# A graph kernel's adjacency build: wide register loads, seven PSUM banks, and two of six products on GpSimd

## The chip, the cores and the metric

The kernel runs on one core of one Trainium2 chip. The metric is device time in microseconds, from the start to the end of one execution. The engines are TensorE (PE, with its weight loads as PEld), VectorE (DVE), ScalarE (ACT), GpSimd (POOL) and SyncE (SP); each has its own instruction stream and its own sequencer, and they meet at semaphores. SP, ACT and POOL also issue DMAs.

## What is computed

A four-layer graph network over 6250 nodes of 128 values and 200000 edges sorted by their destination: an attention layer, a sum over neighbours, a two-step weighted convolution, and a graph attention layer, each on the layer norm of the running x. Layers 0 to 2 gather source rows, weight them per edge and sum them per destination. The core of what they need is this:

```python
sums = segment_sum(weighted, dst)            # layer 0: per-edge weight sigmoid(sum(edge_attr))
agg  = segment_sum(x[src], dst)              # layer 1: weight 1, a count
msg  = x[src] * ew[:, None]                  # layer 2: weight edge_weight
agg  = segment_sum(msg, dst)
```

The kernel turns these three sums into dense products. It first builds, for each of three kinds of weight (a count, edge_weight, the sigmoid), an adjacency matrix over all pairs of destination and source, and then multiplies by it. The last layer, a softmax over the edges of a destination, is done edge by edge in windows.

## The kernel before, in words

The source number is split in a low part (128 values, the partition) and a high part (49 blocks). Two neighbouring destinations form a pair, so the adjacency matrix of a pair is 128 partitions by 98 columns, padded to SEG = 100. Three kinds of weight lie side by side: 300 columns, in one PSUM bank of 512. There are 3136 pairs and 1563 tiles of 128 edges. A step is one tile against one pair; since both are sorted, 4699 steps go through them, rounded up to BSTEPS = 4704. After each step either the tile or the pair moves on.

For one step PE adds up to the bank of the present pair: a one-hot matrix of the low parts (place_hot, 128 edges by 128) times a matrix of 128 edges by the columns (prod). The columns of a count are the one-hot of the high part and the destination's parity; the weighted ones are that one-hot times the edge's weight. For accuracy each of the two weights is split in three bf16 parts, so there are six weighted products (2 x PARTS) of 98 columns. PE streams the first part of both weights with the count (300 columns, line 1051) and then twice 200 columns (line 1055). Ahead of each step it clears the next pair's bank by a matmul with zeros over two columns (line 1044). ACT copies the bank of the pair before to SBUF (line 895); SP stores every round of ROUND = 16 such slots to the three adj matrices in HBM (line 561). Which bank a step uses and into which slot its copy goes is known only at run time: PE and ACT load these numbers from bank_rows into registers, four values at a time (lines 1036, 1039, 882 and 885).

DVE makes prod and place_hot for BATCH = 8 steps at a time into one of two buffers (make_steps): the one-hot of the high part (line 1500), that of the low part (1501), the parity (1502), then four multiplications, one for each two steps, with all six weighted products (1507). The per-edge numbers are gathered by POOL in chunks of CHUNK = 128 steps (line 729), shifted by DVE, turned by PE (turn_step_rows, line 1024), cast by ACT (take_tab) and split by DVE (split_parts). The loops of PE, ACT, DVE and SP have a body of PER_LOOP = 2 chunks, 256 steps, and run LOOPS = 18 times.

The order is set by counters. `step_added` counts PE's steps, `pair_copied` ACT's copies, `batch_ready` DVE's batches. PE's clearing matmul of step j waits for copy j - 2; ACT's copy j waits for step j - 1 and for copy j - 1; DVE's batch i waits for PE's batch i - 2; SP waits for 16 copies and for the round before to have landed; ACT waits for the round of the same half of evac, two rounds ago. POOL has no arithmetic in the build.

After the build three layers read the adjacency back and multiply (4200 to about 6500 us), and the windows of the last layer follow (to the end).

Of the kernel before, what the change touches and what calls it, by code (L numbers as in the profile page):

```python
# [5 lines left out]
P = 128  # L6
# [8 lines left out]
TCOLS = -(-TILES // P)  # L15
# [14 lines left out]
NSEG = 3  # L30
ROUND = 16
BATCH = 8
CHUNK = P
# [5 lines left out]
LOOPS = (BCHUNKS - 1) // PER_LOOP  # L39
assert LOOPS * PER_LOOP == BCHUNKS - 1  # L40
BANK = 512
BANKS = 4
SLOTS = PAIRS + 2 * ROUND
FIELDS = 5
F_LO, F_Q, F_DST, F_W, F_SIG = range(FIELDS)
PLAIN = 3
PARTS = 3
TAB_FIELDS = PLAIN + 2 * PARTS
COUNTED, WEIGHTED, SIGMOID = range(NSEG)
# [48 lines left out]
def build(nc, x, src, dst, edge_attr, edge_weight, w, out):  # L98
    ctx = ExitStack()
    with ctx:  # L100
# [12 lines left out]
        bank_rows_d = dram("bank_rows_d", [KINDS, BCOLS], I32)  # L113
# [42 lines left out]
        step_no = sb("step_no", [P, BCHUNKS])  # L156
        step_row = sb("step_row", [P, CHUNK])
# [6 lines left out]
        step_t = sb("step_t", [P, BCHUNKS])  # L164
        step_t_i = sb("step_t_i", [P, BCHUNKS], I32)
        step_off = sb("step_off", [P, 2, BCHUNKS])
        bank_rows = sb("bank_rows", [1, PER_LOOP, KINDS, CHUNK], I32)

# [26 lines left out]
        def carve(base):  # L195
# [16 lines left out]
        pair_row_i = piece(KINDS * CHUNK)[0:BCHUNKS, :].bitcast(I32).rearrange("p (i s) -> p i s", i=KINDS)  # L212

        piece = carve(arena)
        evac = [piece(NSEG * ROUND * SEG).rearrange("p (w c) -> p w c", w=NSEG) for _ in range(2)]
        prod = [piece(BATCH * (1 + 2 * PARTS) * SEG // 2).bitcast(BF16).rearrange("p (q c s) -> p q c s", q=BATCH // 2, s=2) for _ in range(2)]
        place_hot = [piece(BATCH * P // 2).bitcast(BF16).rearrange("p (q c s) -> p q c s", q=BATCH // 2, s=2) for _ in range(2)]
        step_stage = [piece(FIELDS * P).rearrange("p (k e) -> p k e", k=FIELDS) for _ in range(2)]
        step_tab = [piece(TAB_FIELDS * P // 2).bitcast(BF16).rearrange("p (k s) -> p k s", k=TAB_FIELDS) for _ in range(2)]
        iota_b = piece(P).bitcast(BF16).rearrange("p (c s) -> p c s", s=2)  # L220
        step_rest = piece(2 * P).rearrange("p (k s) -> p k s", k=2)
# [36 lines left out]
        win_step = bank_rows[:, :, :, :].rearrange("p a k s -> p (a k s)")[:, 0:DEPTH * STEP_KINDS * WIN]\  # L258
            .rearrange("p (i k s) -> p i k s", i=DEPTH, k=STEP_KINDS)
# [6 lines left out]
        ps_tab = [psum[:, 4 * BANK:4 * BANK + PLAIN * P], psum[:, 5 * BANK:5 * BANK + 2 * P]]  # L266
# [49 lines left out]
        batch_ready = sem("batch_ready")  # L316
        step_added = sem("step_added")
# [92 lines left out]
        ADDED0, COPIED0, SUMMED0, YT0, DONE0 = ROUND, 2, CRING, CRING, 1  # L410
# [61 lines left out]
        TAB_LOADS = 7  # L472

# [14 lines left out]
        def _(sp):  # L488
# [42 lines left out]
            def load_banks(c, slot):  # L531

                sp.dma_start(bank_rows[:, slot, :, :],
                             bank_rows_d.rearrange("(a k) s -> a k s", a=1)[:, :, bass.ds(c * CHUNK, CHUNK)])\
                    .then_inc(bank_rows_loaded, 16)
# [7 lines left out]
            def store_rounds(k, n):  # L543

                base = []
                for q in range(0, n, 4):
# [6 lines left out]
                    for r in range(q, q + m):  # L553
# [6 lines left out]
                        for i in range(NSEG):  # L560
                            sp.dma_start(adj[i].rearrange("p (s c) -> p s c", c=SEG)[:, bass.ds(base[r], ROUND), :]
                                         .rearrange("p s c -> p (s c)"), evac[half][:, i, :]).then_inc(pairs_stored[half], 16)
                        if r == 0 and not isinstance(k, int):
                            load_banks(k * PER_LOOP + 1, 1)
# [5 lines left out]
            store_rounds(LOOPS, BROUNDS - LOOPS * PER_LOOP * CHUNK // ROUND)  # L570
# [92 lines left out]
        def _(pool):  # L663
# [10 lines left out]
            pool.iota(step_no[:, :], [[P, BCHUNKS]], base=0, channel_multiplier=1,  # L674
# [30 lines left out]
            pool.dma_start(bank_rows_d.rearrange("k (c p) -> c k p", p=CHUNK), pair_row_i[:, :, :]).then_inc(bank_rows_stored, 16)  # L705
# [20 lines left out]
            for c in range(BCHUNKS):  # L726
                if c >= 2:
# [3 lines left out]
                    .then_inc(step_rows_landed[c % 2], 16)  # L731

# [63 lines left out]
        def _(act):  # L796
# [70 lines left out]
            def take_tab(c, slot):  # L867

                act.wait_ge(step_rows_turned, c + 1)
                act.copy(step_tab[slot][:, PLAIN:PLAIN + 2, :], ps_tab[1].rearrange("p (k s) -> p k s", k=2))  # L870
                act.copy(step_tab[slot][:, 0:PLAIN, :], ps_tab[0].rearrange("p (k s) -> p k s", k=PLAIN)).then_inc(step_tab_ready, 1)

            def copy_pairs(k, n):


                for j in range(n):
# [4 lines left out]
                    if j % 4 == 0:  # L881
                        _, bank = nc.values_load_multi_w_load_instructions(  # L882
                            bank_rows[0:1, slot, R_PREV, at:at + 4], engines=ACT_ONLY, min_val=0, max_val=(BANKS - 1) * BANK,
                            skip_runtime_bounds_check_because="a bank is one of BANKS by construction")
                        _, place = nc.values_load_multi_w_load_instructions(  # L885
                            bank_rows[0:1, slot, R_PLACE, at:at + 4], engines=ACT_ONLY, min_val=0, max_val=(ROUND - 1) * SEG,
                            skip_runtime_bounds_check_because="a round passes fewer than ROUND pairs by construction")
                    half = j // ROUND % 2
                    if j % ROUND == 0:
                        act.wait_ge(pairs_stored[half], k * (16 * NSEG * PER_LOOP * CHUNK // ROUND // 2)  # L890
                                    + 16 * NSEG * (j // ROUND // 2 + 1))
# [1031 lines left out]
```

## Time and profile before

| | us |
|---|---|
| median of 3 runs | 9645.09 (9630.77 to 9679.83) |
| the profiled execution | 9633.83 |
| its span, first to last instruction | 9631.6 |
| PE busy in the span | 6961.4 (72%) |
| DVE busy | 3768.2 (39%) |
| ACT busy | 2679.1 (28%) |
| POOL busy | 1790.9 (19%) |

Busy time is time in which an engine executes; register, branch, semaphore and DMA-issuing instructions of the sequencers are not counted in it. A line's idle time is that of its engine just ahead of it, with what ended it. "Issue" is idle time that no semaphore explains. Times in the trace count from the start of the span.

### The profile page before, as it was taken

The numbers are of one execution on the slowest core, as the hardware profiler recorded it, in microseconds if no ns is written. First come the engines' busy times: TensorE is split into PE (matmuls) and PEld (weight loads), VectorE is DVE, ScalarE is ACT, GpSimd is POOL, SyncE is SP. The second block draws the span as 40 slices with busy tenths as digits, with TensorE's granted clock in tenths as the row PEclk, the third lists the DMA queues.
The fourth block names the chain that finished last, engine by engine and source line by source line (L and its number), as shares of the span: only waits on it lengthen the run. The fifth ranks groups of instructions, "written<-read, shape, count | busy, mean of one in ns | idle before, by whom it ended". The sixth has DMA issues, their size and how long they took to land.

```text
span 9631.6 us, 177080 instructions
## 1 busy us (share of the span) xinstructions
PE 6961.4 (72%) x48287; PEld 5460.6 (57%) x48287; DVE 3768.2 (39%) x7389; ACT 2679.1 (28%) x7276; POOL 1790.9 (19%) x1742
## 2 busy tenths in 40 slices
PE   2777777777777777789999999994255556555556
PEld 1444444455444544489999999994133334333334
DVE  6666565665666565632211111112122322222223
ACT  2444444444444444511111000001011111111112
POOL 1000000000000000000000000004655666565550
PEclk8667766666667666789999999996566666666667
DMA  5444444444444444476667666761111111111110
GB/s 186 188 182 187 187 188 179 187 190 186 181 186 188 189 186 181 188 269 261 261 274 279 278 274 278 280 274 42 46 42 43 44 44 45 42 44 44 42 41 19
DMA packets 261153, 1547.23 MB, mean 161 GB/s; under 512 B 56005, under 2 KB 86805, under 8 KB 233680
## 3 DMA queue, kind: packets, MB, share of 16 engines
q1 hardware_dynamic: 201528, 1406.81, 37.2%
q0 software_dynamic: 58704, 129.89, 5.0%
q8 instruction: 396, 6.49, 0.3%
q14 instruction: 395, 3.24, 0.1%
q10 hardware_dynamic: 130, 0.80, 0.0%
HBM read 795.79 MB, written 743.11 MB: 160 GB/s over the span
## 4 chain that ended last, share of the span: by engine, by line
PE 62%; issue 17%; ACT 7%; another core or an unknown queue 6%; ACTq 3%; DVE 3%; DMA 1%; POOL 0%; SPq 0%; DVEq 0%; POOLq 0%
PE psum L1090 23%; PE psum L1051 11%; PE psum L1055 11%; PE psum L1279 7%; ACT field L895 6%; PE psum L1257 5%; PE psum L1044 2%; ACT field L986 1%; ACTq L885 1%; PE psum L1277 1%; ACTq L895 1%; ACTq L882 0%; PE psum L1156 0%; DMA field<-in_edge_attr 0%
## 5 line engine op out<-in xcount | busy, mean ns | idle before, releaser
L895 ACT COPY field<-psum x4704 | 1922.5, 409 | 2039.8 <-PE psum L1055 1000.7
L1090 PE MATMUL psum<-field 128*128 128x128 f32 x19208 | 2256.8, 277 | 25.7 <-issue 22.9
L1090 PEld LDWEIGHTS psum<-field 128*128 128x128 f32 x19208 | 2233.5, 189 | 26.6 <-issue 26.6
L1055 PE MATMUL psum<-field 128*128 128x200 bf16 x9408 | 2183.0, 326 | 0.0
L785 POOL DMA_INDIRECT field<-head_table,cmp x1563 | 1613.9, 1033 | 1090.0 <-issue 452.0
L1051 PE MATMUL psum<-field 128*128 128x300 bf16 x4704 | 1769.1, 376 | 30.7 <-DVE field L1507 6.3
L1507 DVE TENSOR_TENSOR field<-field 128x1176 bf16<-128x1176 bf16 x2352 | 1651.7, 765 | 0.0
L1044 PE MATMUL psum<-zero_b 128*128 128x2 bf16 x4704 | 896.5, 191 | 993.1 <-issue 637.0
L1044 PEld LDWEIGHTS psum<-zero_b 128*128 128x128 bf16 x4704 | 564.9, 120 | 1572.1 <-issue 1443.0
L1055 PEld LDWEIGHTS psum<-field 128*128 128x128 bf16 x9408 | 964.9, 115 | 298.2 <-issue 3.3
L986 ACT COPY field<-psum x1611 | 432.0, 268 | 1976.1 <-PE psum L1279 920.6
L1500 DVE TENSOR_TENSOR field<-field 128x784 bf16<-128x784 bf16 x588 | 334.1, 568 | 1555.9 <-PE psum L1055 1554.6
L1277 PE MATMUL psum<-zero_b 128*128 128x2 bf16 x1611 | 292.2, 181 | 880.0 <-ACT field L986 501.0
L1279 PE MATMUL psum<-field,params 128*128 x3222 | 862.8, 391 | 2.2 <-issue 0.2
L1854 DVE TENSOR_TENSOR params<-iota,cmp 128x1024 f32<-128x1024 f32 x202 | 247.2, 1224 | 1435.8 <-PE psum L1279 1178.7
L1277 PEld LDWEIGHTS psum<-zero_b 128*128 128x128 bf16 x1611 | 174.9, 109 | 1053.2 <-issue 1039.2
L729 POOL DMA_INDIRECT field<-tile_rows,step_t_i x37 | 47.7, 1290 | 3656.4 <-PE psum L1024 3610.2
L1279 PEld LDWEIGHTS psum<-field,params 128*128 128x128 f32 x3222 | 625.9, 242 | 68.3 <-issue 2.0
L1051 PEld LDWEIGHTS psum<-field 128*128 128x128 bf16 x4704 | 567.7, 121 | 155.4 <-issue 22.2
L1257 PE MATMUL psum<-field,cmp 128*1 128x132 f32 x3126 | 568.4, 356 | 63.0 <-DVE field L1851 35.1
L935 ACT COPY work<-psum 128x128 f32<-128x128 f32 x196 | 52.3, 267 | 1547.8 <-PE psum L1130 1547.8
L1257 PEld LDWEIGHTS psum<-field,cmp 128*1 128x1 f32 x3126 | 313.1, 105 | 285.7 <-issue 56.3
(282 smaller groups left out, 2941.8 us busy)
## 6 DMA issues: line engine op xcount, KB each, us to landing
adj<-field SPq DMA_DIRECT2D x882, 800.0 KB, 5.0
field<-adj SPq DMA_DIRECT2D x196, 3200.0 KB, 10.0
field<-head_table,cmp POOLq DMA_INDIRECT x1563
field<-in_edge_attr SPq DMA_DIRECT2D x4, 3072.0 KB, 27.3
head_table<-field SPq DMA_DIRECT2D x7, 476.0 KB
tile_rows<-field SPq DMA_DIRECT2D x1, 3328.0 KB, 19.7
right_edges<-zeros SPq DMA_DIRECT2D x1, 3328.0 KB, 19.8
place_rows<-right_edges SPq DMA_DIRECT2D x25, 128.0 KB
```

The source lines that it names most:

```text
L785: pool.indirect_dma_start(out=rows3[:, (i * WIN + t) * ROW3:(i * WIN + t + 1) * ROW3], out_offset=None, in_=head_table, in_offset=bass.Ind ...
L895: act.copy(evac[half][:, :, bass.ds(place[j % 4], SEG)], banks[:, bass.ds(bank[j % 4], NSEG * SEG)].rearrange("p (w c) -> p w c", w=NSEG)) ...
L986: act.copy(AGGX[:, bass.ds(at[j % 4], AGG_W)], banks[:, bass.ds(bank[j % 4], AGG_W)]).then_inc(block_copied, 1)
L1044: pe.matmul(banks[:, bass.ds(after[j % 4], 2)], zero_b[:, :], zero_b[:, 0:2], start=True, stop=True, skip_group_check=True)
L1051: pe.matmul(banks[:, bass.ds(cur[j % 4], NSEG * SEG)], hot, pr[:, 0:NSEG * SEG], start=False, stop=True, skip_group_check=True)
L1055: mm = pe.matmul(banks[:, SEG:][:, bass.ds(cur[j % 4], 2 * SEG)], hot, pr[:, col0:col0 + 2 * SEG], start=False, stop=True, skip_group_chec ...
L1090: mm = pe.matmul(ps_y[slot][:, 0:D], source[:, hi, :], adj_in[slot][:, :, 2 * hi:2 * hi + 2], start=(hi == 0), stop=(hi == NB - 1))
L1257: mm = pe.matmul(ps_seam[0:1, 0:AGG_W], win_tab[:, i, T_CARRY, e:e + 1], rows[:, i * WIN + e, :, 0:DH3 + 1], start=(e == 0), stop=(e == ti ...
L1277: pe.matmul(banks[:, bass.ds(after[j % 4], 2)], zero_b[:, :], zero_b[:, 0:2], start=True, stop=True, skip_group_check=True)
L1279: pe.matmul(banks[:, bass.ds(cur[j % 4], AGG_W)], hot3[:, t // SUB % HOTS, j % SUB, :], rows3[:, bass.ds(row[j % 4], ROW3)].rearrange("p ( ...
L1500: dve.tensor_tensor(first, counting(HI2), per_step(F_Q, HI2), ALU.is_equal).then_inc(group_hot, 1)
L1507: ins = dve.tensor_tensor(parts, first[:, q, :, :].rearrange("p (a c) s -> p a c s", a=1) .to_broadcast([P, 2 * PARTS, HI2, 2]), tab[:, PL ...
```

## The change

- Register loads take 16 values, once a round, from a table laid out by round (`bank_rows_d` and `bank_rows`).
- The build uses BUILD_BANKS = 7 banks in place of 4; the bank number, pair modulo 7, is made on DVE ahead of the build by a multiplication and a shift. The turned per-edge numbers (ps_tab) move to the eighth bank, so CHUNK becomes 64 and a loop body 128 steps, with 36 loops and a tail of 96 steps.
- The columns of prod are put in another order (the third parts, the second parts, the first parts, the count), so that PE's three matmuls of a step all write from the same first column.
- A copy of ACT that repeats a pair (no new pair has begun) goes to one of DUMPS = 4 slots that are not stored. ACT waits only at every second step, for the copy three before it; PE's clearing matmul waits only at every second step, for copies further back.
- Of the six weighted products, the two of the third part (columns 0 to 199) are made by POOL, as two tensor_tensor a batch over all 8 steps; DVE's four multiplications then have four products each. PE waits for `thirds_ready` as well as `batch_ready`. POOL waits for DVE's first one-hot of the batch (`group_hot`) and has the gathers of later chunks between its batches.

The core of the diff:

```diff
-CHUNK = P
+CHUNK = 64
...
-LOOPS = (BCHUNKS - 1) // PER_LOOP
+LOOPS = BSTEPS // (PER_LOOP * CHUNK)
+TAIL_STEPS = BSTEPS - LOOPS * PER_LOOP * CHUNK
...
+BUILD_BANKS = 7
+DUMPS = 4
+EVAC_SLOTS = 2 * ROUND + DUMPS
...
-        ADDED0, COPIED0, SUMMED0, YT0, DONE0 = ROUND, 2, CRING, CRING, 1
+        ADDED0, COPIED0, SUMMED0, YT0, DONE0 = ROUND, BUILD_BANKS - 3, CRING, CRING, 1
...
-            for c in range(BCHUNKS):
+
+            def gather_steps(c):
+
                 if c >= 2:
                     pool.wait_ge(step_rows_turned, c - 1)
                 pool.indirect_dma_start(out=step_stage[c % 2].rearrange("p k e -> p (k e)"), out_offset=None,
                                         in_=tile_rows, in_offset=bass.IndirectOffsetOnAxis(ap=step_t_i[:, c:c + 1], axis=0))\
                     .then_inc(step_rows_landed[c % 2], 16)
+
+            for c in range(3):
+                gather_steps(c)
+            pool.wait_ge(banks_cleared, 1)
+            for b in range(BSTEPS // BATCH):
+                c, at = b * BATCH // CHUNK, b * BATCH % CHUNK
+                pool.wait_ge(group_hot, b + 1)
+                first = prod[b % 2][:, :, COUNT_AT:COUNT_AT + HI2, :]
+                for part in range(2):
+                    ins = pool.tensor_tensor(prod[b % 2][:, :, part * SEG:part * SEG + HI2, :], first,
+                                             step_tab[c % 2][:, part, at:at + BATCH].rearrange("p (q a s) -> p q a s", a=1, s=2)
+                                             .to_broadcast([P, BATCH // 2, HI2, 2]), ALU.mult)
+                ins.then_inc(thirds_ready, 1)
+                if at == CHUNK * 3 // 4 and c + 3 < BCHUNKS:
+                    gather_steps(c + 3)
...
-                    if j % 4 == 0:
-                        _, bank = nc.values_load_multi_w_load_instructions(
-                            bank_rows[0:1, slot, R_PREV, at:at + 4], engines=ACT_ONLY, min_val=0, max_val=(BANKS - 1) * BANK,
...
                     if j % ROUND == 0:
+                        q = at // ROUND
+                        _, bank = nc.values_load_multi_w_load_instructions(
+                            bank_rows[0:1, slot, q, R_PREV, :], engines=ACT_ONLY, min_val=0, max_val=(BUILD_BANKS - 1) * BANK,
...
-                    act.wait_ge(step_added, k * (PER_LOOP * CHUNK) + (j + ADDED0))
-                    act.wait_ge(pair_copied, k * (PER_LOOP * CHUNK) + (j + COPIED0))
-                    act.copy(evac[half][:, :, bass.ds(place[j % 4], SEG)],
...
+                    if j % 2 == 0:
+                        act.wait_ge(step_added, k * (PER_LOOP * CHUNK) + (j + 1 + ADDED0))
+                        act.wait_ge(pair_copied, k * (PER_LOOP * CHUNK) + (j - 2 + COPIED0))
+                    act.copy(evac[:, :, bass.ds(place[j % ROUND], SEG)],
...
-                    pe.wait_ge(pair_copied, k * (PER_LOOP * CHUNK) + (j - 1 + COPIED0))
-                    pe.matmul(banks[:, bass.ds(after[j % 4], 2)], zero_b[:, :], zero_b[:, 0:2], start=True, stop=True,
+                    if j % 2 == 0:
+                        pe.wait_ge(pair_copied, k * (PER_LOOP * CHUNK) + (j + 4 - BUILD_BANKS + COPIED0))
+                    pe.matmul(build_banks[:, bass.ds(after[j % ROUND], 2)], zero_b[:, :], zero_b[:, 0:2], start=True, stop=True,
                               skip_group_check=True)
                     if j % BATCH == 0:
+                        pe.wait_ge(thirds_ready, k * (PER_LOOP * CHUNK // BATCH) + (j // BATCH + 1))
+                        pe.sem_inc(chunk_open, 1)
                         pe.wait_ge(batch_ready, k * (PER_LOOP * CHUNK // BATCH) + (j // BATCH + 1))
...
-                    pe.matmul(banks[:, bass.ds(cur[j % 4], NSEG * SEG)], hot, pr[:, 0:NSEG * SEG],
-                              start=False, stop=True, skip_group_check=True)
-                    for part in range(1, PARTS):
-                        col0 = (1 + 2 * part) * SEG
-                        mm = pe.matmul(banks[:, SEG:][:, bass.ds(cur[j % 4], 2 * SEG)], hot, pr[:, col0:col0 + 2 * SEG],
+                    for part in range(PARTS):
+                        first, end = (PARTS - 1 - part) * 2 * SEG, (PARTS - part) * 2 * SEG + (SEG if part == 0 else 0)
+                        mm = pe.matmul(build_banks[:, bass.ds(cur[j % ROUND], end - first)], hot, pr[:, first:end],
                                        start=False, stop=True, skip_group_check=True)
...
-                        parts = pr[:, q, SEG:, :].rearrange("p (k c) s -> p k c s", c=SEG)[:, :, 0:HI2, :]
+                        parts = pr[:, q, 2 * SEG:COUNT_AT, :].rearrange("p (k c) s -> p k c s", c=SEG)[:, :, 0:HI2, :]
...
-                                                .to_broadcast([P, 2 * PARTS, HI2, 2]),
-                                                tab[:, PLAIN:, s0:s0 + 2].rearrange("p k (a s) -> p k a s", a=1)
+                                                .to_broadcast([P, VALUES - 2, HI2, 2]),
+                                                tab[:, 2:VALUES, s0:s0 + 2].rearrange("p k (a s) -> p k a s", a=1)
```

## Rows read from the trace of the kernel before

**Rows 1.** The page's first line: the span.
```profile
span 9631.6 us, 177080 instructions
```
**Rows 2.** Windows: length, busy time by engine (instructions), granted clock, DMA share, GB/s.
```profile
148.00:4129.00 3981.00, 2958.23 (x18996) 1953.15 (x18996) 2407.20 (x4342) 1941.56 (x4776) 45.71 (x35) 0.69 0.47 186
4200.00:6600.00 2400.00, 2359.49 (x20292) 2351.56 (x20291) 415.81 (x1584) 227.67 (x747) 3.77 (x4) 0.99 0.66 263
2000.00:2006.80 6.80, 5.89 (x35) 4.14 (x36) 3.97 (x7) 3.65 (x9) 0.00 (x0) 0.50 0.18 72
2006.80:2013.60 6.80, 4.62 (x35) 2.55 (x33) 3.97 (x7) 3.27 (x8) 0.00 (x0) 1.00 0.77 313
2008.50:2009.50 1.00, 1.00 (x8) 0.62 (x8) 1.00 (x2) 0.70 (x2) 0.00 (x0) 1.00 1.00 410
```
**Rows 3.** Waits, 148 to 4129 us: who <- for whom, total us, times, longest.
```profile
DVE field L1500 <- PE psum L1055: 1554.6, 577, 9.7
PEld psum L1044 <- issue: 1442.6, 1486, 7.5
```
**Rows 4.** Groups by line, 148 to 4129 us: busy us, mean ns, idle before.
```profile
L895 ACT COPY field<-psum x4704 | 1922.5, 409 | 2039.8 <-PE psum L1055 1000.7 <-issue 636.7 <-ACT field L895 393.1
L1507 DVE TENSOR_TENSOR field<-field 128x1176 bf16<-128x1176 bf16 x2352 | 1651.7, 765 | 0.0
```
**Rows 5.** Timeline of PE and ACT in the build: start, duration, line, idle before.
```profile
2002.41 0.21 PE L1044 MATMUL psum<-zero_b 128*128 128x2 bf16 x1
2003.02 0.21 PE L1044 MATMUL psum<-zero_b 128*128 128x2 bf16 x1
...
2003.98 0.41 ACT L895 COPY field<-psum  x1 [0.20 <-PE psum L1055]
2004.89 0.41 ACT L895 COPY field<-psum  x1 [0.51 <-PE psum L1055]
...
2098.96 0.16 PE L1044 MATMUL psum<-zero_b 128*128 128x2 bf16 x1
...
2099.30 0.16 PE L1044 MATMUL psum<-zero_b 128*128 128x2 bf16 x1
...
2105.03 0.18 PE L1044 MATMUL psum<-zero_b 128*128 128x2 bf16 x1 [5.18 <-issue]
```
**Rows 6.** One line's instructions: register loads, ns least/median/most; second row one load.
```profile
L1036 PEldq TENSOR_LOAD <-bank_rows x1176: 327/335/1502, 145.7 to 4125.4; - x196
...
L882 ACTq TENSOR_LOAD <-bank_rows x1: 925/925/925, 2009.8 to 2009.8; - x1
```
**Rows 7.** The same view: PE's loop branches of the build, windows and layers.
```profile
L1064 PEldq COMPARE_BRANCH  x18: 79/4586/5042, 363.4 to 4051.6; - x18
...
L1283 PEldq COMPARE_BRANCH  x8: 79/3540/4077, 7228.5 to 9527.4; - x8
...
L462 PEldq COMPARE_BRANCH  x60: 76/208/240, 4238.1 to 6521.1; - x60
```
**Rows 8.** Timeline of ACT at 6550 us: seven activations in a row.
```profile
6550.75 2.80 ACT L811 ACTIVATE field<-X,small  x7 [0.73 <-DVEq L1740]
```
**Rows 9.** Timeline of DVE, one batch of the build.
```profile
2000.95 0.57 DVE L1500 TENSOR_TENSOR field<-field 128x784 bf16<-128x784 bf16 x1 [3.18 <-PE psum L1055]
2001.43 0.68 DVE L1501 TENSOR_TENSOR field<-field 128x1024 bf16<-128x1024 bf16 x1
...
2002.11 2.81 DVE L1507 TENSOR_TENSOR field<-field 128x1176 bf16<-128x1176 bf16 x4
```
**Rows 10.** Groups by line of POOL over the span.
```profile
L729 POOL DMA_INDIRECT field<-tile_rows,step_t_i x37 | 47.7, 1290 | 3656.4 <-PE psum L1024 3610.2 <-DMA tile_rows<-field 45.9 <-issue 0.3
...
L664 POOL MEMSET work<- 128x1664 int32 x1 | 1.5, 1484 | 0.3 <-POOLq L1915 0.3
...
L665 POOL MEMSET zeros<- 128x416 f32 x1 | 0.4, 444 | 0.0
```
**Rows 11.** Timeline of SP: the three stores of a round.
```profile
2007.72 1.77 SPq L561 DMA_DIRECT2D adj<-field  x3
```

More of the change, by code:

```diff
@@ L38 @@
 PER_LOOP = 2
-LOOPS = (BCHUNKS - 1) // PER_LOOP
-assert LOOPS * PER_LOOP == BCHUNKS - 1
+LOOPS = BSTEPS // (PER_LOOP * CHUNK)
+TAIL_STEPS = BSTEPS - LOOPS * PER_LOOP * CHUNK
+assert CHUNK < TAIL_STEPS and BCHUNKS == LOOPS * PER_LOOP + 2
 BANK = 512
 BANKS = 4
+BUILD_BANKS = 7
+DUMPS = 4
+EVAC_SLOTS = 2 * ROUND + DUMPS
+MOD_MUL, MOD_SHIFT = 2341, 14
+assert all((g * MOD_MUL >> MOD_SHIFT) == g // BUILD_BANKS for g in range(BCOLS + BUILD_BANKS)) and BCOLS * MOD_MUL < 2 ** 24
 SLOTS = PAIRS + 2 * ROUND
@@ L45 @@
 F_LO, F_Q, F_DST, F_W, F_SIG = range(FIELDS)
-PLAIN = 3
+TAB_ORDER = (F_W, F_SIG, F_LO, F_Q, F_DST)
 PARTS = 3
-TAB_FIELDS = PLAIN + 2 * PARTS
-COUNTED, WEIGHTED, SIGMOID = range(NSEG)
+VALUES = 2 * PARTS
+TAB_FIELDS = VALUES + 3
+B_LO, B_Q, B_DST = range(VALUES, TAB_FIELDS)
+WEIGHTED, SIGMOID, COUNTED = range(NSEG)
+COUNT_AT, PARITY_AT = VALUES * SEG, (VALUES - 1) * SEG + HI2
 KINDS = 4
@@ L316, in build @@
         batch_ready = sem("batch_ready")
+        thirds_ready = sem("thirds_ready")
         step_added = sem("step_added")
@@ L472, in build @@
         TAB_LOADS = 7
+        CONSTS = 13
         def span_of(a, w, n):
@@ L561, in store_rounds @@
                             sp.dma_start(adj[i].rearrange("p (s c) -> p s c", c=SEG)[:, bass.ds(base[r], ROUND), :]
-                                         .rearrange("p s c -> p (s c)"), evac[half][:, i, :]).then_inc(pairs_stored[half], 16)
-                        if r == 0 and not isinstance(k, int):
+                                         .rearrange("p s c -> p (s c)"),
+                                         evac[:, i, half * ROUND * SEG:(half + 1) * ROUND * SEG]).then_inc(pairs_stored[half], 16)
+                        if r == 0:
                             load_banks(k * PER_LOOP + 1, 1)
@@ L888, in copy_pairs @@
                     half = j // ROUND % 2
                     if j % ROUND == 0:
+                        q = at // ROUND
+                        _, bank = nc.values_load_multi_w_load_instructions(
+                            bank_rows[0:1, slot, q, R_PREV, :], engines=ACT_ONLY, min_val=0, max_val=(BUILD_BANKS - 1) * BANK,
+                            skip_runtime_bounds_check_because="a bank is one of BUILD_BANKS by construction")
+                        _, place = nc.values_load_multi_w_load_instructions(
+                            bank_rows[0:1, slot, q, R_PLACE, :], engines=ACT_ONLY, min_val=0, max_val=(EVAC_SLOTS - 1) * SEG,
+                            skip_runtime_bounds_check_because="a round passes fewer than ROUND pairs by construction")
@@ L898, in copy_pairs @@
+                    if at == CHUNK * 3 // 4 and not (isinstance(k, int) and slot == 1):
                         take_tab(k * PER_LOOP + slot + 1, (slot + 1) % 2)
@@ L1062, in _ @@
             pe.wait_ge(banks_cleared, 1)
-            pe.matmul(banks[:, 0:2], zero_b[:, :], zero_b[:, 0:2], start=True, stop=True, skip_group_check=True)
+            pe.matmul(build_banks[:, 0:2], zero_b[:, :], zero_b[:, 0:2], start=True, stop=True, skip_group_check=True)
             with pe.Fori(0, LOOPS) as k:
                 add_steps(k, PER_LOOP * CHUNK)
-            add_steps(LOOPS, BSTEPS - LOOPS * PER_LOOP * CHUNK)
+            add_steps(LOOPS, TAIL_STEPS)
             pe.wait_ge(loaded_w, 16 * WLOADS)
@@ new lines, in step_index @@
+                c.then(dve.memset(in_rounds(flag_rows)[:, :, 0], 0.0))
+                c.then(dve.tensor_tensor(in_rounds(t), in_rounds(g),
+                                         in_rounds(g)[:, :, 0:1].to_broadcast([BCHUNKS, CHUNK // ROUND, ROUND]), ALU.subtract))
+                c.then(dve.tensor_tensor(t, t, half_row[:, :], ALU.add))
+                c.then(dve.tensor_tensor(g, dump_row[:, :], t, ALU.subtract))
+                c.then(dve.tensor_tensor(g, g, flag_rows[:, :], ALU.mult))
@@ L1417, in step_index @@
+                c.then(dve.tensor_tensor(t, t, g, ALU.add))
+                c.then(dve.tensor_scalar(g_i[:, :, R_PLACE, :], in_rounds(t), float(SEG), None, ALU.mult))
                 dve.sem_inc(bank_rows_ready, 1)
```

148 lines of the change are left out of this document (79 added, 69 removed).

## The prediction

> **What bounds the kernel now.** I read the span first [rows 1], then the windows by stage [rows 2]: the build of the pair rows, from 148 to 4129 us, takes 3981 us and is the only stage that the change touches beyond a little setup. The reader is to see that no engine fills it: PE is busy for 2958 us, DVE for 2407, ACT for 1942, POOL for 46, and the DMA share is 0.47. The build has 588 batches of 8 steps, so 6.77 us a batch.
>
> Next come the costliest lines and the waits of that stretch. DVE sits idle for 1555 us waiting for PE's last product [rows 3], ACT for 1001 us waiting for PE [rows 4], and the weight loads of the clearing matmul start late by 1443 us of "issue" [rows 3], which is time of PE's sequencer. The bound is therefore the chain of PE and ACT around their sequencers. The timeline shows its links [rows 5]. At 1.2 GHz two clearing matmuls stand 0.61 us apart, which is the matmuls themselves; at 2.4 GHz, with nothing to wait for, 0.34 us (2098.96 to 2099.30). ACT's copies keep 0.61 us from each other, of which 0.41 is the copy and 0.20 the wait, and 0.91 us (2003.98 to 2004.89) where a register load lies between. A load of 4 values takes 0.33 us, and up to 1.5 [rows 6]; the 0.925 us one of ACT [rows 6] fell into the stretch in which the stores to adj kept all DMA engines busy at 410 GB/s [rows 2]. There are two such loads every 4 steps on either engine. The last row of rows 5 is PE after its loop branch: 5.18 us idle; the branch itself takes 4.6 us, 17 times (the 18th falls through) [rows 7]. Without 17 times 5.2 us (88 us) a batch is (3981 - 88) / 588 = 6.62 us.
>
> **The change part by part, in rounds of 16 steps (2 batches; 13.2 us now).**
>
> *PE.* It streams the same 702 columns a step. Loads: 2 of 16 values in place of 8 of 4. No row shows one of 16: at the least it costs what one of 4 does (0.33), at the most four of them (1.32); I take the middle, 0.83, since the loads move to the start of a round, where the stores of the last round are still ahead or over. One address computation in place of two for the products, and the wait for ACT's copies only every second step, leave a step between 0.34 us and the 0.48 to 0.61 that copies now impose; I take 0.40. At 2.4 GHz a round is 16 x 0.40 + 2 x 0.83 = 8.1 us (6.1 to 9.0 by the ends of the load). At 1.2 GHz it is 16 x 0.61 + 1.1 (a part of the loads hides under queued matmuls) = 10.9 us. Which of the two: in the half-clock stretch of rows 2 PE was busy for 5.89 of 6.8 us and was then granted 2.4 GHz; in that stretch, with the stores' loads in it, for 4.62 of 6.8 us, and over the whole build the mean is 0.69; the stage after the build keeps PE busy throughout at 0.99 [rows 2]. With the holes of the loads gone PE comes closer to that stage. I take two thirds of the rounds at 2.4 GHz: 9.0 us a round, 4.5 us a batch.
>
> *ACT.* With seven banks and dump slots a copy waits for the copy two before it, not for the last. Seven independent activations take 2.80 us, 0.387 us from start to start for a duration of 0.478 [rows 8]; the same overlap of 0.09 makes 0.32 us of the 0.409 us copy [rows 4]. A round is 16 x 0.32 to 0.41 and two loads, 5.8 to 9.2 us; it stays under PE, whose own loads lie beside ACT's since PE may now be three to four copies ahead.
>
> *DVE.* A batch runs from 2000.95 to 2004.92, 3.97 us [rows 9]. Its four products start (2.81 - 0.765) / 3 = 0.68 us apart [rows 4, 9]; with 784 in place of 1176 elements they take the 0.48 us of the first comparison, also 784 elements. So 3.97 - 4 x 0.20 = 3.17 us a batch. This is behind PE already, so it gains nothing by itself.
>
> *GpSimd.* New: two products of 784 elements a batch between DVE's first comparison and PE, which now waits for thirds_ready too, with all its matmuls and the next transposes queued behind that wait. No GpSimd arithmetic is in the trace. From the two memsets, (1484 - 444) / (1664 - 416) = 0.83 ns an element [rows 10]: one pass over the data is 0.65 us and 0.1 to start, three passes (two operands read, one written, never at once) 3 x 0.65 + 0.1 = 2.05 us. I take 1.4, two passes. POOL also gets 74 gathers of 64 rows in place of 37, one every 8 batches at 1.29 us [rows 10], 0.16 us a batch; these stand in one queue with the products. Together 3.0 us a batch (1.7 to 4.3), under PE's 4.5. The loop through the two buffers (first comparison 0.48, products 2.8, PE's batch 4.5, hand-offs 0.4) is 8.2 us for two batches, 4.1 each: under 4.5 too, but close, so I add 0.25 us for hand-offs: 4.75 us a batch.
>
> *Stores.* A round writes 3 x 800 KB; at 410 GB/s [rows 2] that is 6.0 us, and the three issues of a round take 1.77 us [rows 11], of which about 1 us is ahead of the data. A round of 9.5 us covers 7.0; were the rest at once, 7.0 us a round would be the floor.
>
> *Loop.* 128 steps in place of 256, so 35 branches that jump back in place of 17. The one with a body of 192 smaller steps takes 3.5 us, that of the layers with three blocks 0.21 [rows 7]; half of the present body is nearer to the first. I take 4.5 us with the restart: 158 us (7 to 180).
>
> *Setup and chunk work.* Some twenty more small DVE instructions ahead of the build, each below the 0.57 us of one with 784 elements [rows 9]: 0 to 11 us, I take 3. Twice the transposes, table copies and splits at half the size: about nothing; DVE's and ACT's idle time hides them, and uncovered they are a few tenths of a us every 8 batches.
>
> Sum: 588 x 4.75 + 158 + 3 = 2954 us in place of 3981, 1027 us less. The profiled execution has 9633.83 us (2 us around its span), 0.1% under the median of 9645.09: 9634 - 1027 = **8607 us**, and I forecast 8610.
>
> **The rivals.**
>
> *DVE and GpSimd take turns.* Both read two SBUF tensors. Nothing in the trace shows two such instructions at once: in the build POOL only gathers. If one holds the other off, a batch is 3.17 + 2 x 1.4 + 0.2 = 6.2 us; a branch of PE then partly hides (3 us left): 588 x 6.2 + 105 = 3751, and **9404 us**. With cheap products (0.75) it is 4.9 us a batch and hardly differs from the forecast.
>
> *The same, dear: the slower side.* At 2.05 us a product a batch is 7.5 us, 588 x 7.5 + 50 = 4460, and 10113 us. It decides from the point where 588 x P + 105 = 3981, P = 6.59: a product of (6.59 - 3.17 - 0.2) / 2 = 1.6 us. I price this rival between that point and the bound, at 1.83: 3.17 + 3.66 + 0.2 = 7.03 us a batch, 588 x 7.03 + 105 = 4239 us, **9892 us**. For it speaks that three passes are within the bounds; against it that 1.6 is over the middle of them and that PE's batch would have to hide wholly under the pair.
> The Trainium skill states this rule (SBUF — State Buffer, Who interferes with whom): a DVE instruction with two SBUF inputs and a GpSimd instruction that reads SBUF exclude each other for a whole instruction. Its GPSIMD Engine Reference (Performance versus the Vector engine) measures 4497 ns for a two-input product of 2048 elements; by that, 784 would be an estimated 1.72 us, and the sum by both pages some 9780 us. No run here shows either yet.
>
> *The clock stays at 1.2 GHz.* Then PE is 10.9 to 11.5 us a round, 5.6 a batch: 588 x 5.6 + 158 = 3451, **9104 us**. For it: the build's mean of 0.69 [rows 2]; against it the busy stage at 0.99.
>
> *The change gives less than it says:* 16-value loads at 1.32 or more, met by stores as the 0.925 us one was. A round is then 9.0 + 3 = 12 us, 6.0 a batch, 9340 us.
>
> **How the numbers follow.** Engines beside each other as summed (8250 to 8900): 0.50. Turns at a middling price (8900 to 9580): 0.16. Clock (8950 to 9300): 0.10. Loads (9000 to 9580): 0.04. Turns at a price about the break-even (9586 to 9682): 0.05. Dear turns, slower: 0.15. The range reaches from the store floor and cheap loads, 8250, to 9600; above it lies about 0.18. A change over 0.5% is about what a measurement of this kernel can tell from none; so faster 0.80, same 0.05, slower 0.15.
>
> **What would show it.** Right: batches near 4.75 us, the granted clock of the build over 0.8, register loads two in 16 steps, and PE as the one that DVE waits for. GpSimd's products show their price directly. DVE products that last longer than 0.57 us while POOL works, or POOL products that last as long as a DVE instruction and their own time, mean turns. Branches on PE of 0.2 us would give back some 140 us. Wrong at large: PE waiting for thirds_ready in every batch.

## The result, and the profile after

The changed kernel takes 9329.54 us (median of 9 runs, 9250.94 to 9367.3) beside 9645.27 us of the kernel before: a ratio of 0.9661 [0.9631, 0.969]. That is 316 us less, where the forecast had 1027 us less. The time lies inside the range, at its far end, and next to the 9404 us of the rival "DVE and GpSimd take turns". The range held only because it was drawn wide enough to take in the rivals.

The page of the kernel after, first its span and busy lines, then the costliest groups that bear on the build (busy us, mean ns of one, idle before and its releaser):

```profile
span 9333.2 us, 165535 instructions
...
PE 6356.0 (68%) x48472; PEld 5281.9 (57%) x48472; DVE 4665.7 (50%) x7623; ACT 2414.0 (26%) x7276; POOL 4180.5 (45%) x2958
...
L766 POOL TENSOR_TENSOR field<-field 128x784 bf16<-128x784 bf16 x1176 | 2375.4, 2041 | 1191.2 <-DVE field L1553 1191.2
...
L1560 DVE TENSOR_TENSOR field<-field 128x784 bf16<-128x784 bf16 x2352 | 1804.0, 825 | 0.0
...
L1555 DVE TENSOR_TENSOR field<-field 128x16 bf16<-128x16 bf16 x588 | 749.9, 1275 | 0.0
L1553 DVE TENSOR_TENSOR field<-field 128x784 bf16<-128x784 bf16 x588 | 342.7, 583 | 354.1 <-PE psum L1100 344.1
```

DVE was to lose work, and its busy time rose from 3768 to 4666 us. Its four products have 784 elements in place of 1176, and take 825 ns on average in place of 765 [rows 4]. The oddest line is L1555: a comparison of 16 elements for each partition takes 1275 ns. The first one-hot (L1553), 49 times as large, takes 583.

The windows of the build and of the three layers after it (columns as in rows 2):

```profile
148.00:3800.00 3652.00, 2359.78 (x19135) 1772.12 (x19134) 3289.49 (x4554) 1670.57 (x4764) 2449.53 (x1247) 0.77 0.50 201
...
3900.00:6300.00 2400.00, 2352.60 (x20234) 2345.13 (x20233) 417.28 (x1577) 230.03 (x744) 21.64 (x20) 0.99 0.66 261
```

One line's instructions (count, ns least/median/most, first and last start): the copies of ACT, the first and the last of which mark the build:

```profile
L936 ACT COPY field<-psum x4704: 409/414/478, 157.1 to 3807.4; - x196
```

From the first copy to the last are 3650 us, 6.21 us for each of the 588 batches. The rest of the span is 5683 us, against 5651 before (9631.6 less 3981 [rows 2]): but for some 30 us, what changed is the build. DVE is now busy for 3289 of 3652 us, 90%; before it was 2407 of 3981 [rows 2]. PE fell from 2958 to 2360 us and its clock rose from 0.69 to 0.77, so PE's part of the change came, and had nowhere to go.

The waits between 300 and 3500 us (who <- for whom: us, times, longest):

```profile
ACT field L936 <- PE psum L1100: 1409.1, 1135, 7.0
...
DVE field L1553 <- PE psum L1100: 304.7, 133, 8.2
PE psum L1100 <- DVE field L1560: 302.7, 283, 2.5
PE psum L1100 <- POOL field L766: 241.1, 64, 6.7
```

DVE's wait for PE was 1555 us [rows 3]; it is 305 us in this stretch, and 344 in the whole build (L1553 in the first rows above). PE waits for GpSimd only 64 times, 241 us, at places shown below. GpSimd's products cost their time inside DVE's instructions, where no wait shows them. The timeline of DVE and GpSimd (start, duration, engine and line) has the mechanism, in the batch from 2007.57 us:

```profile
2001.91 0.55 DVE L1553 TENSOR_TENSOR field<-field 128x784 bf16<-128x784 bf16 x1
...
2007.57 0.55 DVE L1553 TENSOR_TENSOR field<-field 128x784 bf16<-128x784 bf16 x1
...
2008.04 0.68 DVE L1554 TENSOR_TENSOR field<-field 128x1024 bf16<-128x1024 bf16 x1
...
2008.20 3.73 POOL L766 TENSOR_TENSOR field<-field 128x784 bf16<-128x784 bf16 x2 [1.93 <-DVE field L1553]
...
2008.64 1.45 DVE L1555 TENSOR_TENSOR field<-field 128x16 bf16<-128x16 bf16 x1
...
2010.02 3.28 DVE L1560 TENSOR_TENSOR field<-field 128x784 bf16<-128x784 bf16 x4
```

GpSimd's first product starts beside DVE's second one-hot and, by the times, gets on when that ends. The 16-element comparison, next on DVE, then lasts 1.45 us. The second product holds the second of the four multiplications, merged in the last row, in the same way: it starts at 2010.50 us and lasts 1.85 us, where the others take 0.55. One line's instructions (ns least/median/most) give the price of a turn, in which DVE stands while a product of GpSimd runs:

```profile
L1555 DVE TENSOR_TENSOR field<-field x588: 149/1453/1491, 151.3 to 3799.6; 128x16 bf16<-128x16 bf16 x196
...
L1560 DVE TENSOR_TENSOR field<-field x2352: 548/555/1855, 152.7 to 3803.7; 128x784 bf16<-128x784 bf16 x196
...
L766 POOL TENSOR_TENSOR field<-field x1176: 1487/1887/6932, 150.9 to 3801.0; 128x784 bf16<-128x784 bf16 x196
```

1453 - 149 = 1304 ns for the first product. For the second, the four multiplications take 3.28 us where nothing holds them 1.98 (below): 1.30 us again. Two turns add 2.60 us to a batch that DVE does in 3.06 us alone (next fence): 5.66 us, which is the distance of the two first one-hots above (2001.91 to 2007.57) and of some 220 of the 587 in the build.

About once in eight batches, after the shift of a chunk's numbers, it goes the other way. The timeline of DVE and GpSimd at such a place:

```profile
1262.10 0.55 DVE L1553 TENSOR_TENSOR field<-field 128x784 bf16<-128x784 bf16 x1
...
1262.72 11.28 POOL L766 TENSOR_TENSOR field<-field 128x784 bf16<-128x784 bf16 x4 [2.32 <-DVE field L1553]
...
1263.17 0.15 DVE L1555 TENSOR_TENSOR field<-field 128x16 bf16<-128x16 bf16 x1
1263.25 1.98 DVE L1560 TENSOR_TENSOR field<-field 128x784 bf16<-128x784 bf16 x4
1265.16 0.55 DVE L1553 TENSOR_TENSOR field<-field 128x784 bf16<-128x784 bf16 x1
```

Here DVE runs two batches without a stop, 3.06 us from one first one-hot to the next, and a product of GpSimd takes as much as 6.9 us (the most of L766), in place of 1.5 to 1.9. PE then waits for GpSimd: its 64 waits, of up to 6.7 us, fit the number and the length of these places. It begins with the batch behind the shift every time; why it goes the other way there is not shown, as DVE has no idle time ahead of its first one-hot at 2007.57 us either. With these places, DVE's work for each chunk and the waits for PE that are left, the mean of a batch is 6.21 us and not 5.66.

### The profile page after: what moved, and what is told of

It is laid out like the page before. It is cut to its first block, busy times and chain, and to the rows that moved or that the text cites. A ratio compares the mean times of both kernels' runs of the same rounds, so it can differ in the third digit from the quotient of the medians.

```text
span 9333.2 us, 165535 instructions
## 1 busy us (share of the span) xinstructions
PE 6356.0 (68%) x48472; PEld 5281.9 (57%) x48472; DVE 4665.7 (50%) x7623; ACT 2414.0 (26%) x7276; POOL 4180.5 (45%) x2958
## 4 chain that ended last, share of the span: by engine, by line
PE 47%; DVE 21%; issue 15%; another core or an unknown queue 7%; POOL 4%; ACTq 3%; ACT 2%; DMA 1%; DVEq 0%; SPq 0%; POOLq 0%
PE psum L1135 24%; DVE field L1560 10%; PE psum L1324 8%; PE psum L1100 7%; DVE field L1555 5%; PE psum L1302 5%; POOL field L766 4%; ACTq L923 2%; DVE field L1553 1%; ACT field L1027 1%; PE psum L1322 1%; ACTq L926 1%; ACT field L936 1%; DVE field L1554 1%
## 5 line engine op out<-in xcount | busy, mean ns | idle before, releaser
L766 POOL TENSOR_TENSOR field<-field 128x784 bf16<-128x784 bf16 x1176 | 2375.4, 2041 | 1191.2 <-DVE field L1553 1191.2
L1100 PE MATMUL psum<-field 128*128 128x200 bf16 (+1 forms) x14112 | 2256.9, 317 | 651.6 <-DVE field L1560 352.5
L936 ACT COPY field<-psum x4704 | 1659.5, 415 | 1983.8 <-PE psum L1100 1624.8
L1100 PEld LDWEIGHTS psum<-field 128*128 128x128 bf16 x14112 | 1226.0, 112 | 1067.3 <-issue 716.3
L1560 DVE TENSOR_TENSOR field<-field 128x784 bf16<-128x784 bf16 x2352 | 1804.0, 825 | 0.0
L1089 PE MATMUL psum<-zero_b 128*128 128x2 bf16 x4704 | 860.6, 183 | 636.8 <-issue 391.9
L1027 ACT COPY field<-psum x1611 | 433.6, 269 | 1993.6 <-PE psum L1324 922.4
L1322 PE MATMUL psum<-zero_b 128*128 128x2 bf16 x1611 | 293.2, 182 | 913.1 <-ACT field L1027 537.3
L1555 DVE TENSOR_TENSOR field<-field 128x16 bf16<-128x16 bf16 x588 | 749.9, 1275 | 0.0
L1553 DVE TENSOR_TENSOR field<-field 128x784 bf16<-128x784 bf16 x588 | 342.7, 583 | 354.1 <-PE psum L1100 344.1
L1554 DVE TENSOR_TENSOR field<-field 128x1024 bf16<-128x1024 bf16 x588 | 463.4, 788 | 0.0
```

Of the source, the lines that this page charges most:

```text
L766: ins = pool.tensor_tensor(prod[b % 2][:, :, part * SEG:part * SEG + HI2, :], first, step_tab[c % 2][:, part, at:at + BATCH].rearrange("p ...
L936: act.copy(evac[:, :, bass.ds(place[j % ROUND], SEG)], build_banks[:, bass.ds(bank[j % ROUND], NSEG * SEG)].rearrange("p (w c) -> p w c", ...
L1089: pe.matmul(build_banks[:, bass.ds(after[j % ROUND], 2)], zero_b[:, :], zero_b[:, 0:2], start=True, stop=True, skip_group_check=True)
L1100: mm = pe.matmul(build_banks[:, bass.ds(cur[j % ROUND], end - first)], hot, pr[:, first:end], start=False, stop=True, skip_group_check=True)
L1322: pe.matmul(banks[:, bass.ds(after[j % 4], 2)], zero_b[:, :], zero_b[:, 0:2], start=True, stop=True, skip_group_check=True)
L1554: dve.tensor_tensor(hot, counting(P), per_step(B_LO, P), ALU.is_equal)
```

## The experiments

The theory at this point: the split between DVE and GpSimd costs time, as they take turns, and the rest of the change gives what the forecast had. The rival: the split is cheap, and the loads or the loop gave less than thought.

**1. All six products on DVE.** The changed kernel without the split; GpSimd only gathers.

```diff
-                for part in range(2):
-                    ins = pool.tensor_tensor(prod[b % 2][:, :, part * SEG:part * SEG + HI2, :], first,
...
-                        pe.wait_ge(thirds_ready, k * (PER_LOOP * CHUNK // BATCH) + (j // BATCH + 1))
...
-                        parts = pr[:, q, 2 * SEG:COUNT_AT, :]
+                        parts = pr[:, q, 0 * SEG:COUNT_AT, :]
```

> The changed kernel with all six products back on DVE; POOL only gathers, and PE no longer waits for thirds_ready. Theory (DVE and GpSimd take turns): in the changed kernel a 16-element comparison of DVE lasts 1.45 us in place of 0.15 and a batch 5.66 us, because POOL's two products of 1.87 us hold DVE off. Without them the comparison is back at about 0.16 us, DVE needs 3.97 us a batch and the batches come down to 4.3 to 4.9 us: the build, 3650 us in the changed kernel, takes 2550 to 2950, the kernel 8250 to 8650. Rival (the products relieved DVE, and the register loads, now 1.1 us for 16 values, or the loop through the two buffers set the pace): DVE has 0.8 us more a batch to do, and the time is 9300 to 9800.

Measured: 8575.06 us, ratio 0.8897 [0.8869, 0.8925]. The window of its build (columns as in rows 2):

```profile
148.00:3100.00 2952.00, 2155.30 (x19535) 1688.68 (x19536) 2432.37 (x4622) 1669.74 (x4794) 101.41 (x81) 0.85 0.64 256
```

One line's instructions, ACT's copies and DVE's small comparison:

```profile
L930 ACT COPY field<-psum x4704: 409/414/481, 156.1 to 3029.5; - x196
...
L1547 DVE TENSOR_TENSOR field<-field x588: 151/161/169, 152.1 to 3022.0; 128x16 bf16<-128x16 bf16 x196
```

DVE's products on its page (busy us, mean ns of one, idle before):

```profile
L1552 DVE TENSOR_TENSOR field<-field 128x1176 bf16<-128x1176 bf16 x2352 | 1651.8, 766 | 0.0
```

Two waits of its build (us, times, longest):

```profile
DVE field L1545 <- PE psum L1092: 455.9, 256, 7.0
ACT field L930 <- issue: 281.2, 35, 8.1
```

The comparison takes 161 ns again, the products 766, and DVE again waits for PE. The build is 2873 us, 4.89 us a batch, and the split costs 755 us by the medians (9330 - 8575), 8.6% by the two ratios (0.9661 / 0.8897). The theory holds. Everything but the split is worth 1082 us (9657 of the kernel before, on the same chip, less 8575).

**2. The split alone, on the kernel before.**

```diff
+            for b in range(BSTEPS // BATCH):
...
+                for part in range(2):
+                    col0 = (5 + part) * SEG
+                    ins = pool.tensor_tensor(prod[b % 2][:, :, col0:col0 + HI2, :], first,
...
+                        pe.wait_ge(thirds_ready, k * (PER_LOOP * CHUNK // BATCH) + (j // BATCH + 1))
...
-                        parts = pr[:, q, SEG:, :]
+                        parts = pr[:, q, SEG:5 * SEG, :]
```

> The kernel before with one part of the change alone: the two products of the third parts on POOL, four left on DVE, PE waits for both. Banks, loads of 4 values and chunks of 128 stay. Theory (turns): a batch is a little over DVE's 3.17 us and POOL's 3.75 us less their overlap, 5.7 to 6.9 us on the side of DVE and POOL against 6.62 before; with the loads' holes on PE added it is not hidden: 1 to 6% slower than before, 9740 to 10220. Rival (POOL works beside DVE): DVE was not the bound, so nothing changes, 9600 to 9700.

Measured: 9692.06 us, 1.0031 [1.0009, 1.0052]. By its time the rival's band is right, by its rows the turns are there. One line's instructions:

```profile
L743 POOL TENSOR_TENSOR field<-field x1176: 1801/1887/3323, 155.5 to 4157.1; 128x784 bf16<-128x784 bf16 x196
...
L1521 DVE TENSOR_TENSOR field<-field x588: 1450/1458/1477, 155.9 to 4155.7; 128x16 bf16<-128x16 bf16 x196
```

And DVE's wait for PE in the build:

```profile
DVE field L1519 <- PE psum L1074: 563.1, 477, 6.4
```

All 588 small comparisons are held, none is shorter than 1450 ns. DVE's wait for PE falls from 1555 us [rows 3] to 563: DVE pays the turns out of the time in which it waited anyway, under the 6.8 us batch that PE and ACT set. The same turns that cost 755 us in the fast build cost 0.3% here. My expectation for this run left that cover out.

**3. One product on GpSimd, five on DVE.**

```diff
-                for part in range(2):
+                for part in range(1):
...
-                        parts = pr[:, q, 2 * SEG:COUNT_AT, :]
+                        parts = pr[:, q, 1 * SEG:COUNT_AT, :]
```

> The changed kernel with one product on POOL and five on DVE. Theory (turns): each product on POOL costs a batch its 1.87 us and spares DVE 0.4; with one, DVE and POOL have 3.57 + 1.87 us less what overlaps, 4.6 to 5.2 us a batch, about half way to the kernel without any: 8600 to 9050. Rival (two buffers and loads): 9250 to 9450, as POOL was not the bound.

Measured: 8945.19 us, 0.9275 [0.9252, 0.9298]: half way, 370 us over experiment 1 and 384 us under the changed kernel. One line's instructions:

```profile
L1555 DVE TENSOR_TENSOR field<-field x588: 148/1459/1489, 152.0 to 3383.4; 128x16 bf16<-128x16 bf16 x196
...
L1560 DVE TENSOR_TENSOR field<-field x2352: 649/657/664, 153.4 to 3386.5; 128x980 bf16<-128x980 bf16 x196
```

With one product of GpSimd there is one turn: the small comparison is held, and the multiplications (at most 664 ns) never are. Each product moved to GpSimd takes 4 x 0.11 = 0.44 us of a batch from DVE (766 - 657 ns four times) and gives it 1.30 us of standing.

**4. GpSimd writes, but reads nothing.** Six products on DVE as in experiment 1; GpSimd fills a scratch tile of 3584 values a partition in each batch (but the last four), and PE waits for it as for the products.

```diff
-                    ins = pool.tensor_tensor(prod[b % 2][:, :, part * SEG:part * SEG + HI2, :], first,
...
+                    pool.memset(work[:, :, :], 0.0).then_inc(thirds_ready, 1)
```

> The changed kernel with all six products on DVE; POOL fills a part of work, which nothing reads then, once in each batch but the last four (3584 values a partition; by the two memsets of the trace before about 3.1 us), and PE waits for that as it does for the products. POOL is busy about as long as with the two products, but reads nothing. Theory (two instructions that both read SBUF hold each other off; a rule that the Trainium skill states in SBUF — State Buffer, Who interferes with whom, and that frees a GpSimd instruction which only writes): DVE's 16-element comparison stays near 0.16 us and its products near 0.77 us, and the time is within 2% of the 8575 us of the kernel with all six products on DVE and an idle POOL. Rival (any work of POOL holds DVE off): a batch of 3.97 + 3.1 us, 9700 to 10000.

Measured: 8697.39 us, 0.8991 [0.897, 0.9012], by the ratios 1.1% over experiment 1. One line's instructions:

```profile
L1555 DVE TENSOR_TENSOR field<-field x588: 148/163/173, 152.3 to 3145.0; 128x16 bf16<-128x16 bf16 x196
...
L767 POOL MEMSET work<- x584: 3084/3087/3113, 151.9 to 3127.5; 128x3584 f32 x195
...
L1528 DVE CAST field<-field x74: 227/942/946, 150.1 to 3131.1; 128x128 bf16<-128x128 f32 x74
```

GpSimd is nearly as busy as with two products (3.09 us a batch; two show 3.73), the semaphore and PE's wait for it are there, and DVE's two-input instructions run as if alone. So neither GpSimd's busy time nor the new semaphore explains the loss by itself. What is left is what a product has and this memset lacks: that GpSimd reads from SBUF, beside a DVE instruction with two inputs. (It also computes, and it writes into the buffer that DVE works on; these runs do not part the three.) One thing is held, the first cast of a chunk (942 in place of 227 ns), 74 times: 53 us at most. Where the rest of the 1.1% goes was not followed.

By the Trainium skill (SBUF — State Buffer, Who interferes with whom) a DVE instruction with two SBUF inputs contends with a GpSimd instruction that reads SBUF and not with one that only writes, and a cast can enter a mode that contends with GpSimd at large. The traces agree: 1453 ns beside reading products, 163 ns beside a memset, and 942 ns for the cast. The page's rule is narrower than the expectation has it: two instructions that both read SBUF are not enough, DVE's must have two inputs there or run in such a mode. By the Trainium skill's GPSIMD Engine Reference (Performance versus the Vector engine), which has 4497 ns for an fp32 add of 2048 elements, a product was an estimated 1.72 us; the rows have 1.49 at the least, 1.89 in the median with the waiting for its turn, and 1.30 as what DVE stands.

**5. Experiment 1 with loop bodies of 256 steps**, as in the kernel before. The edit beside `PER_LOOP` only keeps the two buffers of a chunk.

```diff
-PER_LOOP = 2
+PER_LOOP = 4
```

> The kernel with all six products on DVE, with loop bodies of 4 chunks, 256 steps, in place of 2. With 128 steps PE's branch back takes 0.21 us, with 256 steps in the kernel before 4.6 us. Theory (it is the length of the body that makes the branch dear): the branch is back at 3.5 to 5 us, 17 times, 75 us on PE; the batch after a loop's start, which is 10.9 us now in place of about 4.5 because ACT's first loads there meet the stores, comes half as often. The two nearly cancel: 8480 to 8640. Rival (the branch is cheap for another reason, as the address computations): 0.21 us, and 8420 to 8480.

Measured: 8557.58 us, 0.8848 [0.8827, 0.8868]: the best of all, and hardly to be told from experiment 1 (0.2% by the medians, 0.6% by the ratios). PE's loop branch in experiment 1 (count, ns least/median/most):

```profile
L1101 PEldq COMPARE_BRANCH  x36: 76/208/252, 227.0 to 2974.9; - x36
```

And the same here:

```profile
L1099 PEldq COMPARE_BRANCH  x18: 79/3773/4332, 301.8 to 2971.0; - x18
```

The body's length makes the branch dear, as expected, and it makes hardly a difference to the time. Where the branch is cheap, ACT stands at the loop's start: 281.2 / 35 = 8.0 us each time (the "issue" of experiment 1). At an ordinary round its hole is some 2.3 us, as the timeline of ACT in experiment 1 shows (the last column; the first row is a loop's start):

```profile
1492.29 1.35 ACT L930 COPY field<-psum  x4 [8.04 <-issue]
...
1501.93 5.58 ACT L930 COPY field<-psum  x16 [2.20 <-PE psum L1092]
...
1509.89 0.72 ACT L930 COPY field<-psum  x2 [2.38 <-PE psum L1092]
```

The starts thus cost an estimated 35 x 5.7 = 200 us at most. In such a hole lies ACT's first register load of the loop (ns least/median/most):

```profile
L917 ACTq TENSOR_LOAD <-step_words x294: 1004/1016/3581, 149.4 to 3020.0; - x147
```

At each of the 35 starts this load takes about 3.5 us (3.47 in the hole of the first row above), and the other 259 take 1.0; why is not shown. With the long body there are half as many starts, with a branch of 3.8 us and a hole of up to 10.5 us on ACT in each, and the two about balance. That ACT's hole is what the time goes to was not tested by itself.

**6. The kernel before with 16-value loads**, and nothing else.

```diff
-                    if j % 4 == 0:
+                    if j % ROUND == 0:
...
-                            bank_rows[0:1, slot, R_CUR, at:at + 4], engines=PE_ONLY,
+                            bank_rows[0:1, slot, R_CUR, at:at + ROUND], engines=PE_ONLY,
```

> The kernel before with loads of 16 values, one pair of loads a round on PE and on ACT in place of four pairs; all else as before, four banks too. In the changed kernel such a load takes 1.1 us on PE and 1.0 to 1.7 on ACT, so a round has 2.2 us of loads on PE in place of 8 x 0.54 = 4.3. Theory (the chain of the sequencers bounds the kernel before, so what the loads give back is gained): up to 2.1 us a round, 294 rounds, 617 us: 9000 to 9250. Rival (the copies of ACT and the wait for each other bound it, whatever the loads): 9550 to 9700.

Measured: 9543.73 us, 0.9862 [0.9836, 0.9888]: the theory fell, and the time lies just under the rival's band: the loads alone give 1.4%. ACT's timeline:

```profile
2003.12 0.41 ACT L895 COPY field<-psum  x1 [0.19 <-PE psum L1055]
2003.72 0.41 ACT L895 COPY field<-psum  x1 [0.19 <-PE psum L1055]
2004.32 0.41 ACT L895 COPY field<-psum  x1 [0.19 <-ACT field L895]
```

A register load of PE and one of ACT (ns least/median/most):

```profile
L1036 PEldq TENSOR_LOAD <-bank_rows x294: 1101/1104/3784, 146.9 to 3982.8; - x147
...
L882 ACTq TENSOR_LOAD <-bank_rows x294: 1004/1019/3488, 148.3 to 3983.2; - x147
```

A load of 16 values takes 1.10 us on PE, 3.3 times one of four [rows 6], so one saves only 4 x 0.33 - 1.10 = 0.22 us; two a round in 294 rounds make 129 us, about what the run gained. And between the loads the copies keep their 0.60 us from each other, 0.19 of it waiting: with four banks and a wait at every step the chain of PE and ACT is as it was.

**7. Experiment 1 with 4-value loads.**

```diff
-                    if j % ROUND == 0:
+                    if j % 4 == 0:
...
-                            bank_rows[0:1, slot, q, R_CUR, :], engines=PE_ONLY,
+                            bank_rows[0:1, slot, q, R_CUR, j % ROUND:j % ROUND + 4], engines=PE_ONLY,
```

> The kernel with all six products on DVE, with loads of 4 values again, four pairs a round; seven banks, dump slots and one address stay. Theory (loads are the holes in PE's stream): 8 loads a round of 0.33 to 0.95 us in place of two of 1.1: 1 to 2 us a round more, 294 rounds: 8870 to 9170. Rival (with seven banks the loads hide under ACT's copies, and DVE's 4.2 us a batch bound it): 8520 to 8650.

Measured: 8828.65 us, 0.9138 [0.9101, 0.9175]: between the two expectations, 254 us over experiment 1. A wait of PE in the build:

```profile
PE psum L1084 <- ACT field L931: 779.8, 706, 3.7
```

The same wait in experiment 1:

```profile
PE psum L1083 <- ACT field L930: 92.3, 36, 2.8
```

With the loads in small pieces PE runs into ACT's copies 706 times, with wide ones 36 times. With experiments 1 and 6 this divides the gain: seven banks, dump slots, one address and the short body together give 845 us (9674 - 8829) without the wide loads, and no run parts them; the wide loads give 130 us alone (9674 - 9544), and 254 us on top of the banks.

## Why the prediction was wrong

- **The step that failed** is that of GpSimd: "Together 3.0 us a batch (1.7 to 4.3), under PE's 4.5", products laid beside DVE's work. They take turns with it instead: DVE's batch is 3.06 + 2 x 1.30 = 5.66 us, and the mean of all is 6.21. The rival's formula had the turns, and 3751 us of build and 9404, against 3650 and 9330 measured. That it comes so near is partly luck: its 105 us stand for PE's branches, which take 0.21 us each, and its 6.2 us a batch had no term for the batches in which GpSimd is held off, nor for DVE's work for each chunk.
- **The chances** gave the two engines side by side 0.50 and turns, over all prices, 0.36. No row spoke for the first, as none showed two such instructions at once; and the rule of the Trainium skill that stood beside the rival (SBUF — State Buffer, Who interferes with whom) spoke for turns. The order of the chances had no ground.
- **The price of a product**, 1.4 us, was near by luck: 1.30 is what DVE stands, 1.49 the least that one takes. It was the middle between bounds from memsets, and experiment 4 shows why a memset was a poor stand-in: it is a write alone, and that held none of DVE's two-input instructions.
- **The rest of the sum** held. Without the split (experiment 1) the build is 2873 us; the sum had 2954 with DVE at four products. So the forecast of 8610 us fits the kernel without GpSimd's products (8575), and not the changed one. PE's clearing matmuls stand 0.34 us apart in it at 2.4 GHz, as the timeline of experiment 1 shows:

```profile
1501.56 0.16 PE L1083 MATMUL psum<-zero_b 128*128 128x2 bf16 x1
...
1501.90 0.16 PE L1083 MATMUL psum<-zero_b 128*128 128x2 bf16 x1
```

- **The clock**: the granted clock of 0.85 is 70% of the way from 1.2 to 2.4 GHz, where two thirds were taken; beside the held DVE it was 0.77.
- **ACT's copies** stand 0.31 us apart (0.72 for two, less the 0.41 of one), where 0.32 was taken.
- **Loads**: 1.10 us on PE where 0.83 was taken, inside its bounds, and up to 3.58 us on ACT, outside them, at the loops' starts. The rival of dear loads did not decide: experiment 7 shows them worth 254 us.
- **Loop**: 35 x 4.5 = 158 us was laid on PE's branches, which take 0.21 us. By the estimate of experiment 5 up to 200 us come back on ACT at the loops' starts: the size may have been fair, the place was wrong.
- **DVE's own batch**, 3.17 us, is 3.06 where nothing holds it.
- **The stores' floor** of 7.0 us a round was never met: the round of experiment 1 takes 9.77, at 256 GB/s.
- **The signs named ahead.** "DVE products that last longer than 0.57 us while POOL works" came true and decides the case. "Wrong at large: PE waiting for thirds_ready in every batch" did not: the loss is in DVE's instructions, and PE waited for GpSimd 64 times between 300 and 3500 us.
- **Two slips** that decide nothing: the 6.1 us at the low end of PE's round takes 0.34 us a step and not 0.40, so it is not the load's end alone; and the sum by both pages of the Trainium skill comes to 9762 us, where "some 9780" stands.

## What to carry to other kernels

Work moved from DVE to GpSimd runs beside it only if they do not take turns: a product whose inputs GpSimd reads from SBUF cost DVE 1.30 us of standing for 0.44 us of work taken away. Price such a move by turns unless a row with the same kinds of operands shows two such instructions at once. And ask first what it can give: by the prediction's own numbers DVE's 3.97 us a batch with all six products lay under PE's 4.5, so the split had little to win. What it costs depends on who sets the pace: the same split costs 0.3% under a slow PE and 8.6% (0.9661 / 0.8897) once the other parts of the change have freed PE, so run a change of many parts once without each.

## What the runs showed that was not expected

The register loads of the kernel after, first on PE, then the two of ACT, one line's instructions each (ns least/median/most):

```profile
L1080 PEldq TENSOR_LOAD <-step_words x294: 1101/1105/1295, 147.9 to 3795.3; - x147
...
L923 ACTq TENSOR_LOAD <-step_words x294: 1017/1020/3580, 148.6 to 3795.9; - x147
...
L926 ACTq TENSOR_LOAD <-step_words x294: 1031/1725/2292, 149.9 to 3796.9; - x147
```

- The cost of a register load goes nearly with its values: 0.33 us for four [rows 6], 1.10 for sixteen. On ACT the second of the pair has a median of 1.73, and the longest of the first takes 3.6 us, at a loop's start.
- A branch back costs PE 0.21 us with a body of 128 steps and 3.8 us with one of 256, all else equal.
- Either engine can be the one that stands. Mostly it is DVE, for 1.30 us a product; behind the shift of a chunk it is GpSimd, whose product then takes up to 6.9 us. What decides is open: DVE follows itself without idle time in both.
- A memset on GpSimd leaves two-input instructions of DVE alone, and quadruples the first of a chunk's two casts, which have one input (227 to 942 ns).
